# Strassen-Winograd products of an adapter chain: features in one run of matmuls, P3 ahead of P4, and two turned gate blocks instead of three

## The edit

- In a pair from the second on, the features of the next pair are no longer spread behind every third product matmul. The 16 stand together behind the low-rank terms of 22 and 11 and in front of P3. In the first pair all 16 (not 8) stand behind the turn, ahead of the low-rank terms of 22 and 11, which stood behind P4.
- P3 comes before P4, so quarter 21 is done last, not quarter 12. Quarter 22 first takes P5's bank (C), then P7's (B); low rank to 22 goes to bank B.
- The third turned block, of `gh[0] - gh[1]`, is gone. Quarter 12 takes block 0 times `bf2`; quarter 21 takes block 1 times `bf_diff`, which is `bf1 - bf2`, made and split once during the first pair.
- VectorE does `lo_g` ahead of `s2`, `s4` and the splits of S2 and S1; ScalarE does `hi_g` ahead of those of S2 and S1. `gh`, `g_hi` and `g_lo` hold two blocks.

```diff
-        gh = sb("gh", [P, 3, ER])
+        gh = sb("gh", [P, SUBS, ER])
...
-        arena = sb("arena", [P, 200 * KB // 4])
+        arena = sb("arena", [P, 201 * KB // 4])
...
-        g_hi = at("g_hi", 126.5, [P, 3 * P], f32r)
+        g_hi = at("g_hi", 126.5, [P, SUBS * P], f32r)
...
-        g_lo = at("g_lo", 158, [P, 3 * P], f32r)
+        g_lo = at("g_lo", 200, [P, SUBS * P], f32r)
+        bf_diff = at("bf_diff", 156, [P, 2, HALF], f32r)
+        bf_diff_raw = at("bf_diff_raw", 158, [P, HALF])
...                                   # SyncE
                 if q >= 1:
-                    store(q - 1, 12, q)
+                    store(q - 1, 21, q)
...
                 if q >= 0:
-                    store(q, 21, q + 1)
-            store(PAIRS - 1, 12, PAIRS)
+                    store(q, 12, q + 1)
+            store(PAIRS - 1, 21, PAIRS)
...                                   # ScalarE
+                if q == 1:
+                    act.wait_ge(bf_diff_made, 1)
...
                 if q >= 1:
-                    act.wait_ge(rank12, q)
-                nc.scalar.activation(g_hi[:, :], ps[:, T_BANK, 0:3 * P], ACT.Copy).then_inc(g_hi_done, 1)
+                    act.wait_ge(rank21, q)
+                nc.scalar.activation(g_hi[:, :], ps[:, T_BANK, 0:SUBS * P], ACT.Copy).then_inc(g_hi_done, 1)
...
                     set_banks(1)
+                    act.wait_ge(bf_diff_made, 2)
+                    nc.scalar.activation(bf_diff[:, 0, :], bf_diff_raw[:, :], ACT.Copy).then_inc(bf_diff_hi_done, 1)
                     hi_x("S2", 1)
                     hi_x("S1", 1)
...
                         set_banks(q + 1)
+                    hi_g(q)
+                    if q + 1 < PAIRS:
                         hi_x("S2", q + 1)
                         hi_x("S1", q + 1)
-                    hi_g(q)
...                                   # VectorE
-                dve.wait_ge(gh_ready, q + 1)
-                nc.vector.tensor_tensor(gh[:, 2, :], gh[:, 0, :], gh[:, 1, :], sub).then_inc(gh_diff_ready, 1)
...
-            def add_p7(q):
-                dve.wait_ge(product_done["P7"], q + 1)
-                add_bank(q, 22, B_BANK, with_p7)
+            def add_p5(q):
+                dve.wait_ge(product_done["P5"], q + 1)
+                add_bank(q, 22, C_BANK, with_p5)
...
             add_p1(0)
             lo_x("S1", 0)
+
+            nc.vector.tensor_tensor(bf_diff_raw[:, :], bf[:, 0, 0, :].bitcast(f32), ps[:, M_BANK[17], :], sub)\
+              .then_inc(bf_diff_made, 1)
...
                     gate(0)
+                    add_p5(0)
                     lo_x("A11", 1)
                     lo_x("A12", 1)
-                    add_p7(0)
                     lo_g(0)
                     lo_x("A22", 1)
+                    dve.wait_ge(bf_diff_made, 1)
+                    nc.vector.tensor_tensor(bf_diff_raw[:, :], bf_diff_raw[:, :], bf[:, 0, 1, :].bitcast(f32), add)\
+                      .then_inc(bf_diff_made, 1)
...
                     lo_x("S1", 1)
+
+                    dve.wait_ge(bf_diff_hi_done, 1)
+                    nc.vector.tensor_tensor(bf_diff[:, 1, :], bf_diff_raw[:, :], bf_diff[:, 0, :].bitcast(f32), sub)\
+                      .then_inc(bf_diff_lo_done, 1)
...
                         s3(q + 1)
                         s1(q + 1)
+                    add_p5(q)
+                    lo_g(q)
+                    if q + 1 < PAIRS:
                         s2(q + 1)
                         s4(q + 1)
                         lo_x("S2", q + 1)
-                    lo_g(q)
-                    if q + 1 < PAIRS:
                         lo_x("S1", q + 1)
-                    add_p7(q)
                 dve.wait_ge(rank22, q + 1)
-                dve.wait_ge(with_p7, q + 1)
-                add_bank(q, 22, C_BANK, c_done[22])
+                dve.wait_ge(with_p5, q + 1)
+                add_bank(q, 22, B_BANK, c_done[22])
...
                     lo_x("S3", q + 1)
-                dve.wait_ge(rank21, q + 1)
-                add_bank(q, 21, B_BANK, c_done[21])
                 dve.wait_ge(rank12, q + 1)
                 dve.wait_ge(with_p6, q + 1)
                 add_bank(q, 12, C_BANK, c_done[12])
+                dve.wait_ge(rank21, q + 1)
+                add_bank(q, 21, B_BANK, c_done[21])
...                                   # TensorE
-            def h_steps(q):
+            def features(q):
...
-                        if c == KD - 1:
-                            ins.then_inc(h_product[s], 1)
-                        yield
+                    ins.then_inc(h_product[s], 1)
...
+            bf1, bf2 = ([bf[:, h, i, :] for i in range(2)] for h in range(NH))
+            bf12 = [bf_diff[:, i, :] for i in range(2)]
 
             def turn(q):
-                pe.wait_ge(gh_diff_ready, q + 1)
-                for g in range(3):
+                pe.wait_ge(gh_ready, q + 1)
+                for g in range(SUBS):
...
-                product(q, "P5", C_BANK, False, steps if q else none)
+                product(q, "P5", C_BANK, False)
                 if q:
                     turn(q)
 
                 pe.wait_ge(with_p6, q + 1)
-                product(q, "P7", B_BANK, False, steps if q else none)
+                product(q, "P7", B_BANK, False)
                 if q == 0:
                     turn(q)
-                    for _ in range(KD):
-                        next(steps)
-                else:
-                    low_rank(q, 1, 1, C_BANK, rank22, steps)
-                    low_rank(q, 0, 0, A_BANK, rank11, steps)
-
-                pe.wait_ge(with_p7, q + 1)
-                product(q, "P4", B_BANK, False, steps)
-                if q == 0:
-                    low_rank(q, 1, 1, C_BANK, rank22, steps)
-                    low_rank(q, 0, 0, A_BANK, rank11, steps)
-                low_rank(q, 1, 0, B_BANK, rank21, steps)
-
-                pe.wait_ge(c_done[22], q + 1)
-                product(q, "P3", C_BANK, False, steps)
-                low_rank(q, 2, 1, C_BANK, rank12, steps)
-                for _ in steps:
-                    pass
+                    features(1)
+                low_rank(q, 1, bf2, B_BANK, rank22)
+                low_rank(q, 0, bf1, A_BANK, rank11)
+                if 0 < q < PAIRS - 1:
+                    features(q + 1)
+
+                pe.wait_ge(with_p5, q + 1)
+                product(q, "P3", C_BANK, False)
+                low_rank(q, 0, bf2, C_BANK, rank12)
+
+                pe.wait_ge(c_done[22], q + 1)
+                product(q, "P4", B_BANK, False)
+                if q == 0:
+                    pe.wait_ge(bf_diff_lo_done, 1)
+                low_rank(q, 1, bf12, B_BANK, rank21)
```

More of the change, by code:

```diff
@@ L214, in adaln_ffn @@
         bias_ready, b_set, c_set = sem("bias_ready"), sem("b_set"), sem("c_set")
-        with_p1, with_p6, with_p7 = sem("with_p1"), sem("with_p6"), sem("with_p7")
+        with_p1, with_p6, with_p5 = sem("with_p1"), sem("with_p6"), sem("with_p5")
         c_done = {n: sem(f"c_done_{n}") for n in (11, 12, 21, 22)}
@@ L224, in adaln_ffn @@
         part_ready, gates_ready, gh_ready = sem("part_ready"), sem("gates_ready"), sem("gh_ready")
-        gh_diff_ready = sem("gh_diff_ready")
+        bf_diff_made, bf_diff_hi_done, bf_diff_lo_done = (sem(n) for n in ("bf_diff_made", "bf_diff_hi_done",
+                                                                            "bf_diff_lo_done"))
         g_turned, g_hi_done, g_lo_done = sem("g_turned"), sem("g_hi_done"), sem("g_lo_done")
@@ L790, in add_p6 @@
                 add_bank(q, 12, B_BANK, with_p6)
-            def add_p7(q):
-                dve.wait_ge(product_done["P7"], q + 1)
-                add_bank(q, 22, B_BANK, with_p7)
+            def add_p5(q):
+                dve.wait_ge(product_done["P5"], q + 1)
+                add_bank(q, 22, C_BANK, with_p5)
             def lo_g(q):
                 dve.wait_ge(g_hi_done, q + 1)
-                nc.vector.tensor_tensor(g_lo[:, :], ps[:, T_BANK, 0:3 * P], g_hi[:, :].bitcast(f32), sub)\
+                nc.vector.tensor_tensor(g_lo[:, :], ps[:, T_BANK, 0:SUBS * P], g_hi[:, :].bitcast(f32), sub)\
                   .then_inc(g_lo_done, 1)
@@ L938, in h_steps, with product @@
                                                start=(c == 0), stop=(c == KD - 1))
-                        if c == KD - 1:
-                            ins.then_inc(h_product[s], 1)
-                        yield
-            def product(q, name, bank, first, steps):
+                    ins.then_inc(h_product[s], 1)
+            def product(q, name, bank, first):
                 x, dst = op_of(LEFT[name], q), ps[:, 3 * (q % 2) + bank, :]
@@ L953, in product, with low_rank @@
                             n += 1
-                            if n % 3 == 0:
-                                next(steps, None)
                 ins.then_inc(product_done[name], 1)
-            def low_rank(q, g, h, bank, done, steps):
+            def low_rank(q, g, factor, bank, done):
```

(26 more changed lines are left out.)

## The program it belongs to

```python
def cond(x, language_ids, W, Wr, A, B):
    base = jnp.einsum('btd,od->bto', x, W)
    logits = jnp.einsum('btd,ed->bte', x, Wr) + bias            # 8 experts, bias from language_ids
    topw, topi = jax.lax.top_k(logits, 2)
    weights = jax.nn.softmax(topw, axis=-1)
    gates = jnp.sum(jax.nn.one_hot(topi, E) * weights[..., None], axis=-2)
    h = jnp.einsum('btd,erd->bter', x, A)                       # the features: 8 experts x rank 16
    return base + 2.0 * jnp.einsum('bter,bte,eor->bto', h, gates, B)

def ffn(x, lora_A, lora_B, W, bias, lora_weights):
    ...
    return jnp.einsum('bsd,od->bso', x, W) + bias + lora_out    # lora_out: linear in x

x = x + ffn(cond(x, ...), ...)                                  # x: 32 x 64 x 1024, float32
```

## The kernel as it stood

| | before |
|---|---|
| median of 3 runs | 330.87 us (330.65 to 331.05) |
| the profiled execution's own time | 330.82 us |
| its span | 329.0 us |
| PE busy | 323.7 us (98%), 1550 matmuls |
| PEld (weight loads) busy | 271.1 us (82%) |
| DVE busy | 186.7 us (57%) |
| ACT busy | 92.2 us (28%) |
| granted TensorE clock | 0.999 |
| chain that ended last | PE 94%, DVE 2%, DMA 1%, ACT 1% |
| PE's waits, all of them | 1.5 us at L902, 0.3 us at L895, 0.2 us at L866 |
| PE busy from 144 to 300 us (pairs) | 156.0 of 156.0 us |

### One profiled run, no edit

The page is one execution under the profiler, slowest core; times in us unless marked ns, Lnnn a source line. Parts: engine busy times, 40 slices in busy tenths (PEclk is TensorE's granted clock), DMA queues, the critical chain, the costliest instruction groups (busy, mean ns, idle before and its releaser), DMA issues.

```text
span 329.0 us, 4165 instructions
## 1 busy us (share of the span) xinstructions
PE 323.7 (98%) x1550; PEld 271.1 (82%) x1550; DVE 186.7 (57%) x420; ACT 92.2 (28%) x160; POOL 37.2 (11%) x27
## 2 busy tenths in 40 slices
PE   7999999999999999999999999999999999999996
PEld 7778888888888888888888888888888888888884
DVE  1956167364530498858728736835844853872731
ACT  3657143323330534213204103202301320320000
POOL 0778331112211000000000000000000000000000
PEclk9999999999999999999999999999999999999999
DMA  7784211012011536164046036034233334302002
GB/s 205 277 240 150 88 66 64 0 64 67 13 51 66 131 127 192 65 214 172 10 150 226 0 128 240 18 128 164 94 128 129 127 117 129 139 16 81 32 36 91
DMA packets 17083, 36.48 MB, mean 111 GB/s; under 512 B 2984, under 2 KB 4008, under 8 KB 17064
## 3 DMA queue, kind: packets, MB, share of 16 engines
q1 hardware_dynamic: 17064, 36.22, 32.6%
HBM read 27.83 MB, written 8.39 MB: 110 GB/s over the span
## 4 chain that ended last, share of the span: by engine, by line
PE 94%; DVE 2%; DMA 1%; ACT 1%; issue 1%; POOL 0%; SPq 0%; DVEq 0%
PE ps L950 47%; PE ps L897 10%; PE ps L895 10%; PE ps L892 9%; PE ps L937 9%; PE ps L962 2%; PE ps L961 2%; PE ps L963 2%; DMA coef<-in_lora_weights 1%; DVE raw L546 1%; PE ps L970 1%; ACT f_hi L334 1%; DVE f_lo L551 1%; PE ps L866 1%; POOL f_lo L499 0%
## 5 line engine op out<-in xcount | busy, mean ns | idle before, releaser
L950 PE MATMUL ps<-diff,x_S 128*128 128x512 f32 x288 | 77.5, 405 | 0.0
L781 DVE TENSOR_TENSOR x_nat<-ps,x_nat 128x512 f32<-128x512 f32 x56 | 38.6, 691 | 67.8 <-PE ps L963 51.4
L950 PEld LDWEIGHTS ps<-diff,x_S 128*128 128x128 f32 x288 | 50.9, 188 | 8.1
L895 PE MATMUL ps<-f_lo,w_hi 128*128 128x512 f32 x144 | 56.2, 391 | 0.3 <-POOL f_lo L499 0.3
L892 PE MATMUL ps<-f_hi,w_lo 128*128 128x512 f32 x144 | 56.1, 390 | 0.1
L937 PEld LDWEIGHTS ps<-aw,raw_A 128*128 128x128 f32 x256 | 44.9, 188 | 9.2
L387 ACT ACTIVATE x_S<-raw_S 128x512 fp32r<-128x512 f32 x32 | 19.0, 627 | 107.7 <-PE ps L950 77.3
L937 PE MATMUL ps<-aw,raw_A 128*128 128x136 f32 x256 | 46.8, 278 | 0.0
L950 PE MATMUL ps<-direct,x_A 128*128 128x512 f32 x192 | 44.8, 389 | 0.0
L950 PEld LDWEIGHTS ps<-direct,x_A 128*128 128x128 f32 x192 | 36.1, 188 | 7.5
L897 PE MATMUL ps<-f_hi,w_hi 128*128 128x512 f32 x144 | 35.6, 389 | 0.0
(11 more groups left out here) (84 smaller groups left out, 332.1 us busy)
## 6 DMA issues: line engine op xcount, KB each, us to landing
raw_A<-in_xt SPq DMA_DIRECT2D x32, 256.0 KB, 2.8
x_nat<-in_xn SPq DMA_DIRECT2D x16, 512.0 KB, 4.2
out_t<-x_nat SPq DMA_DIRECT2D x32, 256.0 KB, 2.5
raw<-in_w_blocks SPq DMA_DIRECT2D x9, 512.0 KB, 3.3
raw<-in_ffn_w SPq DMA_DIRECT2D x8, 512.0 KB, 4.6
lora<-in_lora_a SPq DMA_DIRECT2D x2, 256.0 KB, 4.1
lora<-in_lora_b SPq DMA_DIRECT2D x2, 256.0 KB, 4.3
bias_row<-in_bias SPq DMA_DIRECT2D x1, 512.0 KB, 4.3
```

The lines of the kernel that those rows point to most:

```text
L781: nc.vector.tensor_tensor(quarter, ps[:, 3 * (q % 2) + bank, :], quarter, add).then_inc(done, 1)
L895: nc.tensor.matmul(dst, hi[:, c, :], f_lo[h][:, c, :], start=False, stop=False)
L950: ins = nc.tensor.matmul(dst, x[:, i, c, :], right(RIGHT[name], c, j), start=(first and n == 0), stop=(n == 3 * KH - 1), skip_group_check= ...
```

## On the chip

Faster: a run takes 0.66% less time than it did.

The changed kernel takes 328.63 us (median of 6 runs, 328.26 to 328.95) where the kernel before takes 330.91 us (330.65 to 331.05): a ratio of 0.9934, 95% interval 0.9924 to 0.9945. The forecast was 327.8 us, 327.1 to 328.8. The direction and the range held; the gain is 2.3 us where 3.1 us were forecast.

The account below looks back on a forecast made before the run. TensorE was taken to bound the kernel from the products on, without waits. Grouped features (2.3 to 2.6 us) and one turn less per pair (0.6 us) gave 330.9 - 2.5 - 0.6 = 327.8 us, range 327.1 to 328.8.

Parts of the forecast that it names:

- TensorE's slots bound the pairs and every one removed counts: From the products on, TensorE is busy through all eight pairs; each slot removed counts in full unless a new wait appears.
- the third turned block: Turns in each pair: three took 0.24 us, so one less saves 0.08 us, eight times 0.6 us.
- no new wait: In the pairs, low-rank matmuls and P4 would not wait for VectorE, which has about 1.5 us of room.
- The way to a slower kernel: VectorE's chain from P5's addition runs late; low-rank terms or P4 wait about 1 us in seven pairs: 334.8 us; slower 0.02.
- the gain of the run of features: Sixteen features together instead of singly: about 0.35 us, up to 0.4, in six pairs, 0.2 in pair 0; 2.3 to 2.6 us.

## Review

### Why the prediction was right, and one term too large

**Main cause.** TensorE has no gap in the pairs, so the time is the sum of its slots, and the change cut that sum by 2.2 us of 208. Gathering the 16 features of a pair (the small float32 matmuls for the next pair) in one run gives 1.4 us of it: with them spread again behind every third product matmul in pairs 1 to 6, and all else left changed, the kernel's stretch from the first product to the last matmul grew by 1.36 us (period of a pair 25.75 to 25.99 us, median 328.63 to 329.81 us). Leaving out the third turned block gives another 0.64 us: with it put back alone the same stretch grew by that much (period 25.83 us). Together 2.0 of 2.19 us. The remaining 0.19 us is mostly pair 0, the first, whose features were left together when those of the other pairs were spread: it gained 0.20 us, 0.12 without its turned block, and 8 of its features that stood alone no longer do. That part was read from the traces, not isolated. The new order of P3 and P4 and of the additions shows next to nothing of its own: in pairs 1 to 6 the two pieces, 0.23 and 0.08 us, are all of the 0.31 us, and if the block is priced at the 0.11 us of the stretch that it left, 0.03 us a pair are left over that no run isolates.

**Right: TensorE's slots bound the pairs and every one removed counts.** It is busy without a wait in both kernels there (154.70 of 154.70 us in the six middle pairs after the change), and what it lost in slots the median shows (2.19 us in the trace, 2.28 us in the medians).

**Right in size, with some luck: the third turned block.** The forecast took 0.08 us a block, 0.6 us for eight; put back alone it cost 0.64 us. But the forecast got it by dividing by three the 0.24 us from the start of the turn to the first product behind it, and that leaves out the late start of the next products. From feature to feature the three blocks made the cycle 1.26 us instead of 0.92 to 0.93, 0.11 us each, and in the last pair the same stretch fell by 0.12 us with one block less. So 0.6 us is the low end of what the runs show; by 0.11 us it would be 0.9 us.

**Right: no new wait.** The forecast read about 1.5 us of room off VectorE's idle time ahead of the addition to quarter 22. What TensorE depends on is another distance, from the end of `g_lo` (the low part of the turned features) to the low-rank matmul that reads it: 2.1 us before, 1.7 us after, in pair 5. P4 waits for nothing, the quarter it depends on is finished more than 6 us before. The way to a slower kernel, about 1 us of waiting in seven pairs, did not occur.

**Too large: the gain of the run of features.** The forecast priced 16 features standing alone at 3.95 us, and a run of 16 at 3.62 us "with the return to products", and so a gain of 0.35 to 0.4 us a pair, 2.1 to 2.4 us in six pairs. Measured: 0.23 us a pair, 1.4 us. The 3.62 us runs from the first feature's start to the first product's start, and the return is not in it. It stands one row later: in the changed kernel the 12 products behind the run take 168.85 - 166.03 = 2.82 us where 12 products behind products take 2.72 us, for a start behind the first is 0.10 us late. For the features standing alone, the measured cycle (0.92 to 0.93 us, less three products' 0.68) does hold that late start. So one side of the subtraction held the return and the other did not. With it the run costs 3.72 us, and the gain would have come out at 0.23 to 0.28 us a pair, half of that in pair 0, and the kernel at about 328.5 to 328.8 us. The row needed was there before the change: 36 products behind 16 features, from 126.48 us to the turn behind them, took 134.75 - 126.48 = 8.27 us, 0.1 more than 36 x 0.227.

```profile
134.75 0.49 PE L970 MATMUL ps<-ident,gh 128*128 128x128 f32 x3
```

**Inside the range by its margin.** The forecast's own terms, 2.3 to 2.6 us and 0.6 us, end at 330.9 - 2.3 - 0.6 = 328.0 us. The measured 328.63 us lies inside the stated range only because that went 0.8 us further, to 328.8 us, and no term was named for it.

**What the grouping saves.** A feature takes nearly the same time wherever it stands; what a single one adds is a return to the products of only 0.016 to 0.018 us. Where the 16 features of a pair stood in one group, in eight groups of two and singly, the period of a pair was 25.75, 25.88 and 25.99 us, almost a straight line in the number of groups. That line is why there was not more to gain: 15 returns are worth a quarter of a microsecond a pair, while the 16 slots themselves (3.6 us) stay. What in the engine makes a return cost this was not isolated.

### What to carry to other kernels

- When an engine is the bound and has no gaps, take the cost of an interleaved item and of a grouped one over the same closed cycle, from a start of product to a start of product at least one slot past the switch; a late start behind the switch belongs to it. The union of busy time (46.8 to 30.9 us here) says nothing about the gain.
- Expect little of gathering small float32 matmuls among fp32r ones (0.017 us for each return saved here), and more of removing one: a turned 128x128 block is 0.08 to 0.12 us by the runs, and the slot of a feature matmul, of which none was removed, is 0.23 us.
- Put one piece back at a time and read the period of the repeated stage: it told 0.08 us a pair (0.3%) apart in single profiles, where the stage ahead of it shifted the total by up to 0.6 us, and it repeated to 0.01 us from pair to pair. Read the stretch that the piece left as well: the turned block came out at 0.08 us put back, at 0.11 to 0.12 us where it was taken away.

### What the runs showed of the hardware that was not expected

Halving the columns of the float32 feature matmuls (136 to 68) shortened their slot by 3.6% only: a run of 16 went from 3.62 to 3.49 us, each of its two records from 0.113 to 0.109 us, with the weight loads back to back. Between these two widths it is the number of such matmuls that costs, not their columns. Whether the weight load that each brings sets this, or a fixed cost of each matmul, no run separates.

The Trainium skill's page "TensorE: Matmul & The Clock Gate", section "LDWEIGHTS (loading the stationary operand)", gives a weight load as its columns divided by 1.2 in ns; an estimate by it for 128 columns is 107 ns. The trace with 68 columns agrees, at 109 ns a record.

The Trainium skill's page "FP8 and Floating Point Precision", section "TensorE Precision Notes", says that true FP32 makes four passes through the array; an estimate at the 2.4 GHz level for 136 columns is 4 x 136 / 2.4 = 227 ns. The trace's 226 ns a feature (granted clock 1.0) fits it, but the 218 ns with half the columns does not follow from it alone: half of the estimate would be 113 ns, so something else sets the slot there, and two weight loads of 109 ns fit.

The start of the pairs varied by 0.56 us between the profiles of these kernels (first P1 at 117.15 to 117.71 us), though their code ahead of it is nearly the same. In the kernel with the latest start TensorE waited 1.3 us for `bf_hi` at L883, which had waited for the load of `coef`; in those with features in twos or a third turned block that wait is not listed. So a difference of a few tenths of a microsecond between two single spans need not be the change's.
